# Products of zeros in the waits of the first 16-wide pairs, at the ends of the expert stages and at a stage head; the expert search in four pieces; one GpSimd split later

## The chip, the cores and the metric

The kernel runs on one core of a Trainium2 chip. The core has TensorE (PE; matrix products, its weight loads shown as PEld), VectorE (DVE), ScalarE (ACT), GpSimd (POOL) and SyncE (SP, which here only issues DMA). The metric is the device time of one execution in microseconds. TensorE's clock is granted at one of two levels, 1.2 or 2.4 GHz; the profile shows it as 0.50 or 1.00.

## The reference

Four layers on a stream x of 512 rows of 256 columns. Each layer adds an attention and then a feed-forward block, each on a normalised x. The parts that the change touches are the two expert layers and the last attention:

```python
x = x + _L0_ffn_ref(_layernorm(x), ...)      # experts, softmax scores
...
x = x + _L2_ffn_ref(_layernorm(x), ...)      # quantised gate/up/down
x = x + _L3_xattn_ref(_layernorm(x), ctx, ...)
x = x + _L3_ffn_ref(_layernorm(x), ...)      # experts, sigmoid scores

# an expert layer: best two of eight, plus a shared expert
scores = jax.nn.sigmoid(logits)              # L0: softmax
top_scores, sel_idx = jax.lax.top_k(scores, TOP_K)
y = sum over experts of silu(x W1) * (x W3) * weight, times W2

# the last attention: 16 heads, 16 wide
q = _qdq(x) @ _qdq(wq).T + bq
k, v = jnp.split(cond @ wkv.T + bkv, 2, axis=-1)
attn = softmax(einsum('bnhd,bmhd->bhnm', q, k) * scale)
out = _qdq(einsum('bhnm,bmhd->bnhd', attn, v)) @ _qdq(wp).T + bp
```

## The kernel before

It is one program of stages, each a block in which every engine has its own list of instructions; engines meet by semaphores, and a stage ends when all have ended. Nothing reorders the lists: the order of the code is the order on the engine.

`pe_stay_awake` issues products of zeros (128x512, bf16) into a PSUM bank that nobody reads. It computes nothing. Such products stand in many waits already.

**Expert stages** (`stage_moe`, once in the first layer and once in the last). The work is cut into U = 20 units: five pairs of experts times four tiles of 128 rows. In the last layer the shared expert stands alone in the first four units, with half as much work. TensorE's loop over s runs the gate and up products of unit s, the down products of unit s - 2 and the transposes of unit s - 1. ScalarE takes the silu and copies the transposed rows (hTa), VectorE multiplies the gate (`gate`, sb_h) and takes the low part of the transposed rows (`turned_low`, hTb), for which the down products wait. GpSimd splits the weights of the next pair into a high and a low part (`split_gate_up`, `split_down`, L741 and L742). VectorE also searches the two best of eight experts, `top2_find` behind unit 1's gate and unit 0's low part, and `top2_combine` one unit later; its last product fills sb_comb, the weights that the gates from unit 4 on read, and in the last layer ScalarE's silu too.

**The last attention** (`stage_l3_attention`). It runs 16 pairs n of heads (16 wide; L3_PAIRS), each in two halves. For each half TensorE makes the scores (L2244, for pair n + 2, two pairs ahead) and the same scores turned (L2281, for pair n); `turn_max` transposes the maxima that VectorE reduced (L2423, L2430), ScalarE copies these into the operand as rows (L2371) and takes the exponentials (L2382), and `values` (L2296) multiplies those by the values of the group of two pairs before. The first group has no values to multiply. SyncE loads the queries in eight slots (L2202), from code that waits for nothing but them. GpSimd splits the first weights of the following expert stage as soon as they are loaded.

**The second feed-forward stage**, `stage_l2_ffn`, starts with products for the keys of the last attention (`keys`), and then turns rows that VectorE has rounded.

## Time and profile before

| | |
|---|---|
| median of 3 runs | 1068.13 us |
| the runs | 1062.68, 1068.13, 1069.21 us |
| profiled execution | 1072.36 us, of which span 1070.6 us |
| mean granted clock of TensorE | 0.962 |
| TensorE busy | 981.4 us |
| VectorE, ScalarE, GpSimd busy | 755.2, 571.9, 319.7 us |

The span is the time from the first to the last instruction. A window row gives, for a stretch of the span, its length, the busy time of each engine and the granted clock. A timeline row gives an instruction's start and duration, its engine and line, and in brackets how long the engine stood idle before it and what released it. Durations of matrix products overlap: at the full clock 256 columns are issued about every 0.12 us, though one is shown as 0.28.

### The profile page before, as it was taken

The page shows a single profiled execution, that of the slowest core. Times are in us where ns is not written, and L with a number is a line of the kernel's source. Part 1 is how long each engine was busy: PE and PEld are TensorE (multiplying, and loading weights), DVE is VectorE, ACT ScalarE, POOL GpSimd, SP SyncE. Part 2 cuts the span into 40 slices and gives each one's busy share as a digit, 9 for nine tenths or more (in the row PEclk, how much of TensorE's full clock was granted, in tenths as well). Part 3 has the DMA queues.
Part 4 walks back from the last instruction along what each step waited for, and adds up shares of the span by engine and source line. Part 5 has one row for each costly group of instructions (what it writes and reads, how often), then busy time and mean ns, then how long its engine had stood idle before and what let it go on. Part 6 is the DMA issues. An engine that isn't in the chain of part 4 may idle for free. (4 is left out here: it accounts for less than half of the span.)

```text
span 1070.6 us, 18995 instructions
## 1 busy us (share of the span) xinstructions
PE 981.4 (92%) x6286; PEld 787.3 (74%) x6303; DVE 755.2 (71%) x2006; ACT 571.9 (53%) x1311; POOL 319.7 (30%) x353
## 2 busy tenths in 40 slices
PE   8899999989999888999999999999997778899887
PEld 5799998977984546787969697878785465455586
DVE  4777777776335458878787887888788886666453
ACT  2556565642222116676776767667674544556232
POOL 3423232146713003525343342525220000010361
PEclk9999999999998989999999999999999999659998
DMA  6110000002202141101110001101000432400210
GB/s 200 40 31 20 31 21 2 1 1 82 82 1 65 50 157 31 31 30 30 30 29 29 29 29 29 43 16 49 0 1 1 72 55 70 109 22 2 60 60 21
DMA packets 43544, 44.55 MB, mean 42 GB/s; under 512 B 5957, under 2 KB 39493, under 8 KB 43077
## 3 DMA queue, kind: packets, MB, share of 16 engines
q1 hardware_dynamic: 43480, 43.72, 14.4%
q8 instruction: 38, 0.62, 0.2%
q14 instruction: 26, 0.21, 0.1%
HBM read 38.30 MB, written 3.83 MB: 39 GB/s over the span
## 5 line engine op out<-in xcount | busy, mean ns | idle before, releaser
L1747 POOL TENSOR_TENSOR sb_late_hrs<-sb_late_hve,sb_mhalf 128x4 f32<-128x4 f32 x56 | 56.9, 1017 | 185.3 <-DVE sb_late_hve L1627 185.3
L190 DVE TENSOR_SCALAR sb_prob<-sb_prob,sb_rinv 128x512 f32<-128x512 f32 (+1 forms) x192 | 105.3, 590 | 3.4
L1494 ACT ACTIVATE sb_prob<-ps,sb_bias 128x512 f32<-128x512 f32 (+1 forms) x128 | 73.1, 578 | 53.5 <-DVE sb_bias L1634 53.5
L1462 ACT ACTIVATE sb_late_qxn<-ps,sb_late_hnb,sb_late_hrs 128x128 f32<-128x128 f32 x224 | 84.3, 464 | 22.1 <-POOL sb_late_hnb L1748 22.1
L201 PE MATMUL ps<-sb_ident,sb_prob 128*128 128x128 f32 x640 | 86.7, 275 | 6.0 <-DVE sb_prob L190 5.5
L138 PE MATMUL ps<-sb_zeros 128*128 128x512 bf16 x319 | 80.9, 406 | 11.8 <-PEq L1045 3.3
L99 POOL TENSOR_TENSOR sb_rstd<-sb_veps,sb_mhalf 128x4 f32<-128x4 f32 x9 | 9.1, 1008 | 257.3 <-DVE sb_veps L90 257.3
L201 PEld LDWEIGHTS ps<-sb_ident,sb_prob 128*128 128x128 f32 x640 | 74.6, 142 | 13.4 <-DVE sb_prob L190 7.1
L1295 PE MATMUL ps<-sb_late_kT,sb_late_qxT 128*128 128x512 f32 x128 | 62.7, 612 | 12.1 <-ACT sb_prob L1494 10.6
L138 PEld LDWEIGHTS ps<-sb_zeros 128*128 128x128 bf16 x327 | 32.8, 103 | 54.0 <-issue 25.6
L459 ACT ACTIVATE sb_l_probTa<-ps 128x512 fp32r<-128x512 f32 x64 | 34.7, 595 | 61.4 <-PE ps L201 61.4
L1633 DVE TENSOR_REDUCE sb_nmax<-ps 128x2 f32<-128x512 f32 (+1 forms) x64 | 61.0, 953 | 6.4 <-PE ps L1295 5.9
L224 PE MATMUL ps<-sb_late_probT,sb_late_v 128*128 128x256 f32 x256 | 60.6, 379 | 0.7 <-ACT sb_late_outb L1511 0.7
L1615 DVE BATCH_NORM_STATS2 sb_late_hst<-ps 128x6 f32<-128x128 f32 x224 | 49.8, 284 | 7.7 <-PE ps L1258 6.3
L224 PEld LDWEIGHTS ps<-sb_late_probT,sb_late_v 128*128 128x128 f32 x256 | 46.8, 190 | 9.9 <-issue 4.9
L2423 DVE TENSOR_REDUCE sb_l_nm<-ps 128x2 f32<-128x1024 f32 x32 | 39.0, 1222 | 21.0 <-PE ps L2244 21.0
L188 DVE RECIPROCAL sb_rinv<-sb_rsum 128x2 f32<-128x2 f32 x96 | 15.5, 162 | 53.4 <-ACT sb_prob L1494 34.1
L179 ACT ACTIVATE sb_prob<-ps,sb_bias,sb_l_rq 128x512 f32<-128x512 f32 x64 | 49.3, 782 | 6.4 <-DVE sb_bias L171 6.4
L1295 PEld LDWEIGHTS ps<-sb_late_kT,sb_late_qxT 128*128 128x128 f32 x128 | 21.7, 189 | 35.9 <-ACT sb_prob L1494 19.4
L167 DVE TENSOR_REDUCE sb_nmax<-ps 128x2 f32<-128x1024 f32 x32 | 39.1, 1222 | 10.4 <-PE ps L155 9.1
L1505 ACT ACTIVATE sb_late_probT<-ps 128x512 f32<-128x512 f32 x64 | 34.6, 599 | 20.3 <-PE ps L201 20.3
L2382 ACT ACTIVATE sb_l_pT<-ps 128x512 f32<-128x512 f32 x64 | 34.8, 595 | 19.0 <-PE ps L2281 18.8
(407 smaller groups left out, 2865.0 us busy)
## 6 DMA issues: line engine op xcount, KB each, us to landing
sb_wo<-in_l_wproj SPq DMA_DIRECT2D x16, 256.0 KB, 2.9
sb_l0e_gu<-in_l_gu SPq DMA_DIRECT2D x10, 352.0 KB, 3.8
sb_l_kst<-l_k_scratch SPq DMA_DIRECT2D x8, 400.0 KB
sb_l3e_gu<-in_l_gu SPq DMA_DIRECT2D x9, 256.0 KB, 3.0
sb_wq<-in_l_wq SPq DMA_DIRECT2D x4, 512.0 KB, 3.9
sb_wo<-in_l_wo SPq DMA_DIRECT2D x4, 512.0 KB, 3.9
sb_wq<-in_l_wq SPq DMA_DIRECT2D x8, 256.0 KB, 3.3
sb_wq<-in_l_wqx SPq DMA_DIRECT2D x8, 256.0 KB, 3.4
```

The lines of the kernel that those rows point to most:

```text
L138: e.matmul(m.ps[:, bank, :], m.zeros[:, 0:P], m.zeros[:, :], start=True, stop=True)
L167: ch(e.tensor_reduce(m.nmax[:, u % 2, :], m.ps[:, bank:bank + 2, 0:kc * P], AX_X, ALU.max, negate=True))
L179: last = e.activation(m.prob[:, u % 2, t, 0:kc * P], m.ps[:, bank + t, 0:kc * P], ACT.Exp, bias=m.bias[:, u % 2, t:t + 1], scale=scale if ...
L190: last = e.tensor_scalar(m.prob[:, u % 2, t, 0:kc * P], m.prob[:, u % 2, t, 0:kc * P], m.rinv[:, u % 2, t:t + 1], None, ALU.mult)
L201: last = e.transpose(m.ps[:, 4 + k // 2, at:at + P], m.prob[:, u % 2, t, k * P:(k + 1) * P], m.ident[:, :])
L224: last = e.matmul(m.ps[:, 7, 0:256], v(k), m.probT[:, u % 2, k * 256:(k + 1) * 256], start=(k == 0), stop=(k == kc - 1))
L1295: last = e.matmul(out, q[:, h, (2 * b + t) * P:(2 * b + t + 1) * P], k, start=True, stop=True)
L1462: last = e.activation(m.rows[:, j % 2, i * P:(i + 1) * P], m.ps[:, bank_of(f, first), i * P:(i + 1) * P], ACT.Identity, scale=m.hrs[:, j, ...
L1494: last = e.activation(m.prob[:, s % 2, t, 0:w], src, ACT.Exp, bias=m.bias[:, s % 2, t:t + 1], scale=SCORE_SCALE, accum_out=m.rsum[:, s % 2 ...
L1615: ch.step(e.bn_stats(m.hst[:, j, i, :], m.ps[:, bank_of(f, first), i * P:(i + 1) * P]))
L1633: ch(e.tensor_reduce(m.nmax[:, s % 2, :], src, AX_X, ALU.max, negate=True))
L1747: ch(e.tensor_tensor(m.hrs[:, j, :], m.hve[:, j, :], m.mhalf[:, 0:4], ALU.pow))
```

## The change

- Products of zeros are added: 4 ahead of the waits of the last two units of both expert stages; 10 behind the keys in the second feed-forward stage; 18 in the last attention, 3 ahead of pair 0's second scores, 1 ahead of the loop, 8 in pair 0 and 6 in pair 1.
- `top2_find` and `top2_combine` become four pieces (`top2_steps`): the maxima, their places, the first four comparisons, and the last four with the product. They follow units 0, 1, 2 and 3's gates, one each.
- GpSimd's split of the first weights of the last expert stage waits for all eight of VectorE's copies out of the attention (`l3_oe`).

```diff
+def top2_steps(e, ch, m, scores, first):
+    def largest():
+        for t in range(NT):
+            ch.step(e.max(m.top8[:, t, :], scores[:, t, :]))
+    def places():
+        ch.wait()
+        for t in range(NT):
+            ch.step(e.max_index(m.topi[:, t, :], m.top8[:, t, :], scores[:, t, :]))
+        ch.wait()
+        ch.step(e.tensor_copy(m.topf[:, :, :], m.topi[:, :, :]))
+    def hot():
+        ch.wait()
+        for t in range(NT):
+            ch.step(e.tensor_scalar(m.hot[:, t, :], m.iota[:, :], m.topf[:, t, 0:1], None, ALU.is_equal))
+    def combine():
+        ch.wait()
+        for t in range(NT):
+            ch.step(e.scalar_tensor_tensor(out=m.hot2[:, t, :], in0=m.iota[:, :], scalar=m.topf[:, t, 1:2],
+                                           in1=m.hot[:, t, :], op0=ALU.is_equal, op1=ALU.add))
+        ch.wait()
+        e.tensor_tensor(m.comb[:, :, first:first + EXPERTS], m.hot2[:, :, :], scores[:, :, :], ALU.mult)\
+            .then_inc(m.moe_comb, 1)
+    return largest, places, hot, combine
...
                 if s >= 2:
                     u = s - 2
                     i, t = divmod(u, NT)
+                    if s >= U:
+                        pe_stay_awake(e, m, 4, GATE_BANK[U % 2])
                     e.wait_ge(m.moe_hT_low, unit0 + u + 1)
...
                 if s >= 1:
                     turned_low(s - 1)
-                if s == 1:
-                    top2_find(e, ch, m, scores)
-                if s == 2:
-                    top2_combine(e, ch, m, scores, shared)
+                if s < NT:
+                    steps[s]()
+                if s == NT - 1:
                     e.wait_ge(m.moe_comb, k_stage + 1)
...
             for i in range(3):
                 keys(i)
+            pe_stay_awake(e, m, 10, 3)
             pe_turn(e, m, n_norm, m.xn2, lambda t: (m.l2f_xi, t + 1))
...
             for par in (1, 0):
                 scores(0, par)
-            pe_stay_awake(e, m, 10, L3_O)
+            pe_stay_awake(e, m, 13, L3_O)
             for par in (1, 0):
                 scores(1, par)
             e.wait_ge(m.l3_zero, 2)
             turn_max(0)
-            pe_stay_awake(e, m, 4, L3_O)
+            pe_stay_awake(e, m, 5, L3_O)
             for n in range(L3_PAIRS):
                 q = n // 2
                 beside = n + 2 if n + 2 < L3_PAIRS else None
                 turned_scores(n, 0, beside)
+                if q == 0:
+                    pe_stay_awake(e, m, 3, L3_O)
                 if n + 1 < L3_PAIRS:
                     turn_max(n + 1)
                 if q:
                     values(q - 1, n % 2 * 2)
+                else:
+                    pe_stay_awake(e, m, 3, L3_O)
                 turned_scores(n, 1, beside)
+                if n == 0:
+                    pe_stay_awake(e, m, 2, L3_O)
                 if q:
                     values(q - 1, n % 2 * 2 + 1)
...
             pool_norm(e, m, n_norm)
             e.wait_ge(m.l3_q_lo, 2)
+            e.wait_ge(m.l3_oe, 8)
             ahead.split_shared(e, m.pool)
```

The first place is TensorE in the last attention, from the second scores to the middle of pair 0. Line 138 is `pe_stay_awake`; before:

```order
L138 MATMUL ps<-sb_zeros 128x512 x10
L2244 MATMUL ps<-sb_l_kst,sb_l_qst 128x512 x4
L2267 MATMUL ps<-sb_ident,sb_sq 128x128 x2
L138 MATMUL ps<-sb_zeros 128x512 x4
L2281 MATMUL ps<-sb_l_qst,sb_l_kst 128x256
L2244 MATMUL ps<-sb_l_kst,sb_l_qst 128x512
L2281 MATMUL ps<-sb_l_qst,sb_l_kst 128x256 x2
L2244 MATMUL ps<-sb_l_kst,sb_l_qst 128x512
L2281 MATMUL ps<-sb_l_qst,sb_l_kst 128x256
L2267 MATMUL ps<-sb_ident,sb_sq 128x128 x2
```

The same place in the changed kernel, where the lines are 9 further down:

```order
L138 MATMUL ps<-sb_zeros 128x512 x13
L2253 MATMUL ps<-sb_l_kst,sb_l_qst 128x512 x4
L2276 MATMUL ps<-sb_ident,sb_sq 128x128 x2
L138 MATMUL ps<-sb_zeros 128x512 x5
L2290 MATMUL ps<-sb_l_qst,sb_l_kst 128x256
L2253 MATMUL ps<-sb_l_kst,sb_l_qst 128x512
L2290 MATMUL ps<-sb_l_qst,sb_l_kst 128x256 x2
L2253 MATMUL ps<-sb_l_kst,sb_l_qst 128x512
L2290 MATMUL ps<-sb_l_qst,sb_l_kst 128x256
L138 MATMUL ps<-sb_zeros 128x512 x3
L2276 MATMUL ps<-sb_ident,sb_sq 128x128 x2
L138 MATMUL ps<-sb_zeros 128x512 x3
```

The real products keep their order; the zeros stand ahead of the waits for sb_sq and for the exponentials, and behind the transposes.

The second place is VectorE in the last expert stage, from unit 1's gate on (sb_l3f_h is a gate, sb_l3f_hTb a low part). Before, with the find ahead of these rows:

```order
L688 CAST sb_topf<-sb_topi 128x32
L903 SCALAR_TENSOR_TENSOR sb_l3f_h<-ps,sb_comb,sb_l3f_silu 128x128
L914 TENSOR_TENSOR sb_l3f_hTb<-ps,sb_l3f_hTa 128x128
L694 TENSOR_SCALAR sb_hot<-sb_iota,sb_topf 128x8 x4
L697 SCALAR_TENSOR_TENSOR sb_hot<-sb_iota,sb_topf,sb_hot 128x8 x4
L700 TENSOR_TENSOR sb_comb<-sb_hot,sb_prob 128x4x8
```

And in the changed kernel:

```order
L691 CAST sb_topf<-sb_topi 128x32
L911 SCALAR_TENSOR_TENSOR sb_l3f_h<-ps,sb_comb,sb_l3f_silu 128x128
L922 TENSOR_TENSOR sb_l3f_hTb<-ps,sb_l3f_hTa 128x128
L696 TENSOR_SCALAR sb_hot<-sb_iota,sb_topf 128x8 x4
L911 SCALAR_TENSOR_TENSOR sb_l3f_h<-ps,sb_comb,sb_l3f_silu 128x128
L922 TENSOR_TENSOR sb_l3f_hTb<-ps,sb_l3f_hTa 128x128
L701 SCALAR_TENSOR_TENSOR sb_hot<-sb_iota,sb_topf,sb_hot 128x8 x4
L704 TENSOR_TENSOR sb_comb<-sb_hot,sb_prob 128x4x8
L911 SCALAR_TENSOR_TENSOR sb_l3f_h<-ps,sb_comb,sb_l3f_silu 128x128 x2
```

The gate of unit 3 and the low part of unit 2 now stand ahead of the last four comparisons and the product, and the gate of unit 4 directly behind them. The maxima have moved ahead of unit 1's gate too.

## Rows read from the trace of the kernel before

**Rows 1.** The page: busy us (share) xinstructions; granted clock in tenths, 40 slices.

```profile
PE 981.4 (92%) x6286; PEld 787.3 (74%) x6303; DVE 755.2 (71%) x2006; ACT 571.9 (53%) x1311; POOL 319.7 (30%) x353
...
PEclk9999999999998989999999999999999999659998
```

**Rows 2.** Windows: us, busy us of each engine (xinstructions), granted clock, DMA share, GB/s.

```profile
955.00:960.00 5.00, 5.00 (x31) 2.61 (x32) 2.85 (x5) 2.98 (x7) 0.00 (x0) 0.50 0.00 0
965.00:970.00 5.00, 4.72 (x49) 2.54 (x49) 3.95 (x6) 4.19 (x9) 0.00 (x0) 1.00 0.00 0
```

**Rows 3.** Timeline: start us, us, engine, line, operation, [idle before <-releaser]; TensorE, first pairs.

```profile
914.60 0.74 PE L2244 MATMUL ps<-sb_l_kst,sb_l_qst 50*128 50x512 f32 x4 [0.69 <-DMA sb_l_qst<-sb_l_qhl]
...
916.74 0.35 PE L2281 MATMUL ps<-sb_l_qst,sb_l_kst 50*128 50x256 f32 x1 [0.16 <-DVE sb_l_nm L2423]
...
918.19 0.44 PE L2267 MATMUL ps<-sb_ident,sb_sq 128*128 128x128 f32 x2 [0.72 <-DVE sb_sq L2430]
...
920.16 0.35 PE L2281 MATMUL ps<-sb_l_qst,sb_l_kst 50*128 50x256 f32 x1 [0.86 <-ACT sb_l_pT L2382]
...
923.58 0.55 PE L2281 MATMUL ps<-sb_l_qst,sb_l_kst 50*128 50x256 f32 x1 [0.41 <-ACT sb_l_pT L2382]
```

**Rows 4.** Timeline of TensorE: starts in pairs 3, 4, 11 and 15.

```profile
929.84 0.69 PE L2267 MATMUL ps<-sb_ident,sb_sq 128*128 128x128 f32 x2
...
934.78 0.69 PE L2267 MATMUL ps<-sb_ident,sb_sq 128*128 128x128 f32 x2
...
964.91 0.38 PE L2281 MATMUL ps<-sb_l_qst,sb_l_kst 50*128 50x256 f32 x1
...
978.60 0.74 PE L2281 MATMUL ps<-sb_l_qst,sb_l_kst 50*128 50x256 f32 x4
```

**Rows 5.** Timeline of SyncE's queue: the last loads of queries.

```profile
922.97 15.83 SPq L2202 DMA_DIRECT2D sb_l_qst<-sb_l_qhl  x24
```

**Rows 6.** Timeline: end of the first expert stage, next stage's head, and a third stage's.

```profile
317.38 0.38 PE L155 MATMUL ps<-sb_l0e_downa,sb_l0f_hTa 128*128 128x256 f32 x1 [1.17 <-DVE sb_l0f_hTb L914]
...
320.22 0.58 PE L155 MATMUL ps<-sb_l0e_downa,sb_l0f_hTa 128*128 128x256 f32 x1 [1.17 <-DVE sb_l0f_hTb L914]
...
324.97 6.93 PE L138 MATMUL ps<-sb_zeros 128*128 128x512 bf16 x20 [1.58 <-PEq L779]
...
328.11 1.38 DVE L93 TENSOR_SCALAR sb_xn<-sb_x,sb_mv,sb_rstd 128x256 f32<-128x256 f32 x4 [1.12 <-POOL sb_rstd L99]
...
359.46 4.48 PE L138 MATMUL ps<-sb_zeros 128*128 128x512 bf16 x20 [1.58 <-PEq L953]
```

**Rows 7.** Timeline of TensorE: the last unit's wait in the last expert stage.

```profile
1063.46 0.39 PE L155 MATMUL ps<-sb_l3e_downa,sb_l3f_hTa 128*128 128x256 f32 x1 [0.93 <-DVE sb_l3f_hTb L914]
```

**Rows 8.** Timeline of TensorE: head of the second feed-forward stage.

```profile
844.72 1.38 PE L112 MATMUL ps<-sb_ident,sb_xn 128*128 128x128 f32 x8 [2.36 <-DVE sb_xn L2054]
...
847.59 0.63 PE L1831 MATMUL ps<-sb_ksq,sb_late_xiT 128*128 128x256 bf16 x2
```

**Rows 9.** Timeline, last expert stage: TensorE's wait; VectorE; GpSimd.

```profile
1022.98 0.58 PE L155 MATMUL ps<-sb_l3e_downa,sb_l3f_hTa 128*128 128x256 f32 x1 [3.55 <-DVE sb_l3f_hTb L914]
...
1018.59 3.52 DVE L697 SCALAR_TENSOR_TENSOR sb_hot<-sb_iota,sb_topf,sb_hot 128x8 f32<-128x8 f32 x4
...
1023.12 0.61 DVE L903 SCALAR_TENSOR_TENSOR sb_l3f_h<-ps,sb_comb,sb_l3f_silu 128x128 f32<-128x128 f32 x2 [0.19 <-ACT sb_l3f_silu L860]
...
1018.47 1.28 POOL L742 TENSOR_TENSOR sb_l3e_gub<-sb_l3e_gu,sb_l3e_gua 128x512 fp32r<-128x512 f32 x1
```

**Rows 10.** Timeline, first expert stage: VectorE's comparisons and low part; TensorE's down products.

```profile
261.48 1.75 DVE L697 SCALAR_TENSOR_TENSOR sb_hot<-sb_iota,sb_topf,sb_hot 128x8 f32<-128x8 f32 x4
...
264.12 0.55 DVE L914 TENSOR_TENSOR sb_l0f_hTb<-ps,sb_l0f_hTa 128x384 fp32r<-128x384 f32 x1
...
268.21 0.28 PE L155 MATMUL ps<-sb_l0e_downa,sb_l0f_hTa 128*128 128x256 f32 x1
```

**Rows 11.** Windows: GpSimd's split in the middle of the pairs.

```profile
941.00:946.00 5.00, 4.73 (x30) 2.54 (x30) 3.38 (x6) 2.79 (x6) 3.62 (x4) 0.50 0.13 45
```

More of the change, by code:

```diff
@@ L676, in pe_logits @@
     last.then_inc(m.logits, 1)
-def top2_find(e, ch, m, scores):
-    for t in range(NT):
-        ch.step(e.max(m.top8[:, t, :], scores[:, t, :]))
-    ch.wait()
-    for t in range(NT):
-        ch.step(e.max_index(m.topi[:, t, :], m.top8[:, t, :], scores[:, t, :]))
-    ch.wait()
-    ch(e.tensor_copy(m.topf[:, :, :], m.topi[:, :, :]))
-def top2_combine(e, ch, m, scores, first):
-    for t in range(NT):
-        ch.step(e.tensor_scalar(m.hot[:, t, :], m.iota[:, :], m.topf[:, t, 0:1], None, ALU.is_equal))
-    ch.wait()
-    for t in range(NT):
-        ch.step(e.scalar_tensor_tensor(out=m.hot2[:, t, :], in0=m.iota[:, :], scalar=m.topf[:, t, 1:2],
-                                       in1=m.hot[:, t, :], op0=ALU.is_equal, op1=ALU.add))
-    ch.wait()
-    e.tensor_tensor(m.comb[:, :, first:first + EXPERTS], m.hot2[:, :, :], scores[:, :, :], ALU.mult)\
-        .then_inc(m.moe_comb, 1)
+def top2_steps(e, ch, m, scores, first):
[21 more added lines that the diff above has]
+    return largest, places, hot, combine
 def plan_experts(m, gu_w, down_w, alone):
@@ L917, in _ @@
             scores = m.prob8 if sigmoid else m.score8
+            steps = top2_steps(e, ch, m, scores, shared)
             if not sigmoid:
```

## The prediction

> **What bounds the kernel now.** I read the page first, for who is busy. TensorE is busy 92% of the span, no other engine over 71%, and the row of granted clocks holds one stretch far under full speed, two slices at 6 and 5 tenths, in the last sixth of the program, and 8 tenths in the last slice [rows 1]. So the time is TensorE's, and what is left besides its work is its waits and the time in which it runs at 1.2 instead of 2.4 GHz. The windows place the stretch: in the 16-wide pairs of the last attention TensorE is busy 5.00 of 5.00 us at a granted 0.50, and a few pairs later 4.72 of 5.00 us at 1.00 [rows 2]. The same code in the same loop runs at either clock.
>
> The timeline of TensorE shows how it came there. In the first pairs it stood idle 0.69 us for a load of queries, 0.16 and 0.72 us for VectorE, 0.86 and 0.41 us for ScalarE, 2.84 us in all [rows 3]. The clock fell amid those waits, at about 920.4, and the windows have it back between 960 and 965. A pair costs 4.94 us at the low clock (929.84 to 934.78) and 3.42 us at the full one (964.91 to 978.60, four pairs, 13.69 us) [rows 4]. At the full clock VectorE and ScalarE are close behind, 3.95 and 4.19 of 5 us [rows 2], so 3.42 us is also about the most that a clock can give there.
>
> **The change, part by part.**
>
> **Zeros in the first pairs.** 18 products of zeros are added: 3 and 1 ahead of pair 0, 8 in pair 0, 6 in pair 1. One costs 0.22 us (20 of them 4.48 us at the full clock [rows 6]), so 18 cost 4.0 us against 2.84 us of waits. That puts pair 2 (923.58) later by at most 1.2 us. But from 920.4 on the kernel before ran this piece at the low clock; with the full clock its own products are quicker by some 0.7 us, so I take 0.4 us later (both ends: 0 and 1.2). If the clock then stays up, pairs 2 to 10 take 9 x 3.42 = 30.8 us in place of 964.91 - 923.58 = 41.33 us [rows 3, 4]. That is **-10.5 + 0.4 = -10.1 us**. The other end is nothing (a rival below). Why I expect the clock to stay: with the zeros TensorE has almost no gap in the stretch in which it fell, and the pairs behind it, which get no zeros, repeat one pattern that held the full clock for the whole of pairs 11 to 15 [rows 4]. Loads are no limit: the last 24 loads of queries are issued from 922.97 to 938.80 [rows 5], while at the full clock pair 10, the first to ask for the last of them, starts at 924.0 + 8 x 3.42 = 951.3.
>
> One rule of the Trainium skill speaks against this term. "TensorE: Matmul & The Clock Gate" (Why this matters for your kernels) asks only that TensorE not stand idle for long between bursts; the longest wait here is 0.86 us, and the clock fell all the same. By that rule the zeros would guard against nothing and this term would be +1.2 us. The same page (A second HAM failure mode) tells of short gaps between groups that make the clock swing, which is what this trace looks like.
>
> **Zeros at the ends of the expert stages.** Each of the last two units gets 4 zeros, 0.88 us, in front of a wait of 1.17 us in the first layer and 0.93 us in the last [rows 6, 7], so they hide. If the cover were gone they would cost 0.9 us a unit. In the first layer the clock fell at the second wait: the first product takes 0.38 us in one unit and 0.58 us in the next. What hangs on it: the last nine products 1.1 us (a unit's products and transposes take 2.84 - 1.17 = 1.67 us at the full clock, the nine products some 1.1 of it, and twice that at half); the closing zeros 0.4 us; and the next stage's 20 zeros, 6.93 us where they take 4.48 us elsewhere, 2.45 us [rows 6]. The transposes behind them wait for VectorE's normalised rows, which end at 329.49; at the full clock the zeros end at 324.97 + 4.48 = 329.45, so nothing else takes the place. **-3.9 us** (ends: 0, if the clock falls at the boundary all the same, and -3.9). At the end of the last layer the clock is down again (8 tenths in the last slice [rows 1]), but no stage follows: some of the last products and the closing zeros, **-0.6 us** (0 to -0.9).
>
> **Ten zeros at a stage head.** In the second layer of feed-forward type TensorE waits 2.36 us for VectorE's rounded rows, and then runs at the low clock: two products of 256 columns take 0.63 us, where at the full clock a single one takes 0.38 and the next is 0.1 behind it [rows 8, 6]. Ten zeros, 2.2 us, fit the wait. Eight transposes, ScalarE's turn behind them and the first two gate products then come 1.2 us sooner: **-1.2 us** (ends: +0.2, -1.5).
>
> **The search in four pieces.** Before, the eight comparisons and the product that fills sb_comb stood in one block behind the low part of unit 1; now four follow it and the rest stand behind unit 2's, and whatever follows on VectorE waits for them. In the last layer TensorE stood idle 3.55 us for the block, whose four last comparisons took 3.52 us while GpSimd worked beside them (one of its operations lasts 1.28 us) [rows 9]. After: the late piece still falls into GpSimd's run and ends at about 1022.5. Behind it must follow ScalarE's part and VectorE's gate of unit 4, which before ended at 1023.12 + 0.61 = 1023.73, 1.4 us behind the block, and unit 3's low part, 0.3 us; so the down products of unit 3 start at 1022.5 + 1.7 = 1024.2. Before, 18 products and their transposes stood between 1022.98 and the same point less three: I count 1.9 us at the full clock, 1024.9, and 1026.4 at the low one. **-0.7 us, to -2.2 with the clock; I take -1.5.** In the first layer the block had no wait behind it, since three of its four comparisons ran ahead of GpSimd's (1.75 us in all) [rows 10]. Moved behind unit 2's low part (264.12 to 264.67, of which the next may overlap 0.4) they fall wholly into that run. With the price of the last layer, 3.52 + 0.20 us, they end at 268.0, and gate and low part of the next unit (0.61 as in the last layer, + 0.55) at 269.2 or a little later, and the down products stood at 268.21: **+1.3 us** (ends: 0 with 1.75 us, +1.7). In sum **-0.2 us**.
>
> The Trainium skill ("SBUF — State Buffer", Who interferes with whom) says that GpSimd and such VectorE operations take a port in turn, each for a whole instruction. By that rule the comparisons cost one GpSimd operation each as long as GpSimd runs, and the first layer loses the +1.7; these rows agree.
>
> **GpSimd's split later.** Four operations, 3.62 us, leave the middle of the pairs [rows 11] and now wait for VectorE's eighth copy, at the stage's end. What they cost VectorE there is already in the 41.33 us. They are needed only at the first gate product of the next stage, some 20 us on. They now lie beside VectorE's chain into the rounding, whose long operations read PSUM or reduce; the small ones may wait for one of them: **+0.2 us** (0 to +1.3). Queued behind them on GpSimd is only the next stage's work.
>
> **Sum:** -10.1 - 3.9 - 0.6 - 1.2 - 0.2 + 0.2 = -15.8 us. The profiled execution took 1072.36 us, so 1056.6. It lies 4.2 us over the median of the three runs; part of that can be the place at which the clock came back in the pairs, which this change takes out, part the profiling. I give 0.6 us for the latter: **1056 us**.
>
> **The rivals.**
> 1. The forecast: the clock holds through the pairs, 1050 to 1061 us. Chance 0.62.
> 2. The clock falls in the pairs all the same. What speaks for it: once down it did not rise through some 35 us in which TensorE had hardly a wait [rows 2], so the kind of work in the pairs may matter as much as the gaps, and that is unchanged. Then the term of -10.1 becomes +1.1 and the sum is -4.6: 1067.8, and 1061 to 1070 by the spread of the runs before. This is also what the first rule above would give. Chance 0.26.
> 3. Slower: TensorE's queue becomes longer at the low clock. If it falls in the zeros, 18 of them cost 7.7 us against 2.84 (+4.9), and if it stays down to the last pair, 5.5 more pairs lose 1.52 us each (+8.4). With the other terms (-5.7) that is 1080 us. It decides from the point where the clock is low at pair 0. Against it: it was full through all the products before. Chance 0.04.
> 4. The pairs gain, but the port is dearer: the search stalls 1.7 us in the first layer with no gain in the last, and the two boundaries lose their clock as before: 1072.4 - 10.1 - 1.2 + 1.7 + 0.4 = 1063. Chance 0.08.
>
> **How the numbers follow.** About 1% is what a measurement of this kernel tells from no change. Faster by over 1% means under 1057.4 us; about two thirds of the first case lies there, and a little of the fourth: 0.45. Slower by over 1% (over 1078.8) is the third: 0.04. Within 1%: 0.51. The range reaches from 1049 (the first case with the late execution's whole 4.2 us off and the better ends) to 1066, half of the second case.
>
> **What would show it.** In the profile after: granted clock 1.00 from 915 to the end of the pairs, the starts of the pairs 3.4 us apart; no wait over 0.4 us in the first two; the 20 zeros behind the first expert stage 4.5 us long; the first gate products of the second feed-forward stage under 0.5 us for two. In the first expert stage a wait of 1 to 2 us on VectorE ahead of unit 3's down products, where there was none, and in the last one a wait of some 2.7 us instead of 3.55. A clock of 0.50 in the pairs would make the prediction wrong by its largest term; no stall in the first layer would make the port's price wrong.

## The result and the profile after

| | before | after |
|---|---|---|
| median | 1068.67 us (4 runs) | 1053.65 us (4 runs) |
| lowest to highest | 1062.68 to 1072.56 | 1052.52 to 1056.28 |
| ratio, 95% interval | | 0.9891, 0.985 to 0.9932 |
| profiled execution, span | 1072.36, 1070.6 us | 1053.76, 1052.0 us |
| mean granted clock | 0.962 | 0.992 |

The changed kernel takes 15.0 us less in the median, and lies within the range of the forecast (1056 us, 1049 to 1066). The ratio with its interval says 7 to 16 us less, with four runs on either side. Run again beside 16 further runs of the kernel before, it was 13.7 us less (experiment 5). Here and below, medians and ratios leave out executions that took over 1.5% more than the fastest of their kernel: eight of the kernel before (two of them far off, at 1139 and 3330 us) and one of experiment 11. The page of the profile after, to be read beside [rows 1]: busy time, and the granted clock in 40 slices.

```profile
PE 972.2 (92%) x6347; PEld 781.2 (74%) x6347; DVE 752.4 (72%) x2006; ACT 571.5 (54%) x1311; POOL 319.6 (30%) x353
...
PEclk9999999999999999999999999999999999999999
```

No slice is under nine tenths of full speed any more. The windows of the first and of a late stretch of the pairs, after (length, busy us of each engine, granted clock, DMA share, GB/s), answer to [rows 2]:

```profile
915.00:920.00 5.00, 5.00 (x31) 2.56 (x30) 4.16 (x8) 3.89 (x9) 0.00 (x0) 1.00 0.57 130
...
955.00:960.00 5.00, 4.72 (x49) 2.52 (x46) 4.14 (x6) 4.04 (x9) 0.00 (x0) 1.00 0.02 3
```

The timeline of TensorE there, after, shows the added zeros (L138) and no wait behind any of them, then one of 0.51 us and pairs 3.4 us apart, from the third to the last. These answer to [rows 3, 4]:

```profile
914.95 0.82 PE L138 MATMUL ps<-sb_zeros 128*128 128x512 bf16 x3
916.01 0.81 PE L138 MATMUL ps<-sb_zeros 128*128 128x512 bf16 x3
917.42 0.61 PE L138 MATMUL ps<-sb_zeros 128*128 128x512 bf16 x2
918.87 0.82 PE L138 MATMUL ps<-sb_zeros 128*128 128x512 bf16 x3
919.75 0.81 PE L138 MATMUL ps<-sb_zeros 128*128 128x512 bf16 x3
921.73 0.35 PE L2290 MATMUL ps<-sb_l_qst,sb_l_kst 50*128 50x256 f32 x1 [0.51 <-ACT sb_l_pT L2397]
922.95 0.44 PE L2276 MATMUL ps<-sb_ident,sb_sq 128*128 128x128 f32 x2 [0.28 <-DVE sb_sq L2445]
926.35 0.44 PE L2276 MATMUL ps<-sb_ident,sb_sq 128*128 128x128 f32 x2 [0.27 <-DVE sb_sq L2445]
...
963.97 0.44 PE L2276 MATMUL ps<-sb_ident,sb_sq 128*128 128x128 f32 x2 [0.28 <-DVE sb_sq L2445]
```

The first expert stage after: VectorE's last four comparisons, TensorE's new wait, the two last units with their zeros, and the next stage's 20 zeros and transposes [rows 6, 10]:

```profile
263.28 3.91 DVE L701 SCALAR_TENSOR_TENSOR sb_hot<-sb_iota,sb_topf,sb_hot 128x8 f32<-128x8 f32 x4
...
268.68 0.39 PE L155 MATMUL ps<-sb_l0e_downa,sb_l0f_hTa 128*128 128x256 f32 x1 [1.19 <-DVE sb_l0f_hTb L922]
...
319.46 1.03 PE L138 MATMUL ps<-sb_zeros 128*128 128x512 bf16 x4
320.80 0.39 PE L155 MATMUL ps<-sb_l0e_downa,sb_l0f_hTa 128*128 128x256 f32 x1 [0.31 <-DVE sb_l0f_hTb L922]
324.17 4.48 PE L138 MATMUL ps<-sb_zeros 128*128 128x512 bf16 x20 [1.58 <-PEq L785]
328.48 1.04 PE L112 MATMUL ps<-sb_ident,sb_xn 128*128 128x128 f32 x8
```

The second feed-forward stage after [rows 8], then the last expert stage's search and the wait behind it [rows 9]:

```profile
839.67 2.32 PE L138 MATMUL ps<-sb_zeros 128*128 128x512 bf16 x10
842.20 1.09 PE L112 MATMUL ps<-sb_ident,sb_xn 128*128 128x128 f32 x8 [0.21 <-DVE sb_xn L2063]
844.47 0.39 PE L1839 MATMUL ps<-sb_ksq,sb_late_xiT 128*128 128x256 bf16 x2
```
```profile
1003.41 3.21 DVE L701 SCALAR_TENSOR_TENSOR sb_hot<-sb_iota,sb_topf,sb_hot 128x8 f32<-128x8 f32 x4
...
1008.54 0.39 PE L155 MATMUL ps<-sb_l3e_downa,sb_l3f_hTa 128*128 128x256 f32 x1 [2.73 <-DVE sb_l3f_hTb L922]
```

**A second reading, for all that follows.** Each execution comes with its span and its mean granted clock. From them its time at the low clock can be worked out: 2 x span x (1 - mean clock), since low is half. The profiled execution of before has 2 x 1070.6 x 0.038 = 81 us, that of after 17. Over the 21 executions of the kernel before that ran beside experiments 1 to 4, it went from 40 to 68 us, median 55, and a straight line through them rises by 0.35 us for each microsecond of it, from 1046.6 us at none. Over eight of the changed kernel it was 13 to 25 us, median 17, with 0.38 and 1047.3. By these lines the two kernels would take nearly the same time at the full clock, and (55 - 17) x 0.35 = 13 us goes with the clock. That is an estimate from a correlation, and the line of before is drawn out from 40 us down to none: its runs beside the later experiments give 0.31 and 0.29 us, and 1049.3 and 1049.6 us at none, which leaves some 2 us for other causes (one is found at the head of the last stage, experiment 9). And the profiled execution of before was no typical one: it had more time at the low clock than any of those 21, and than all but nine of the 45 of 1060 to 1085 us that ran beside experiments 5 to 12.

### The profile page after: what moved, and what is told of

Its sections match the earlier page's. It is cut to its first block and busy times, and to the rows that moved or that the text cites. A ratio compares the mean times of both kernels' runs of the same rounds, so it can differ in the third digit from the quotient of the medians.

```text
span 1052.0 us, 19098 instructions
## 1 busy us (share of the span) xinstructions
PE 972.2 (92%) x6347; PEld 781.2 (74%) x6347; DVE 752.4 (72%) x2006; ACT 571.5 (54%) x1311; POOL 319.6 (30%) x353
## 5 line engine op out<-in xcount | busy, mean ns | idle before, releaser
L138 PE MATMUL ps<-sb_zeros 128*128 128x512 bf16 x371 | 90.6, 394 | 11.3 <-PEq L1053 3.3
L138 PEld LDWEIGHTS ps<-sb_zeros 128*128 128x128 bf16 x371 | 36.1, 100 | 54.9 <-issue 21.2
L224 PEld LDWEIGHTS ps<-sb_late_probT,sb_late_v 128*128 128x128 f32 x256 | 47.7, 194 | 10.1 <-issue 4.9
L1519 ACT ACTIVATE sb_late_outb<-ps,sb_late_smg 128x256 bf16<-128x256 f32 x64 | 30.7, 479 | 22.4 <-PE ps L224 21.9
```

What stands on the lines that cost most here:

```text
L138: e.matmul(m.ps[:, bank, :], m.zeros[:, 0:P], m.zeros[:, :], start=True, stop=True)
L224: last = e.matmul(m.ps[:, 7, 0:256], v(k), m.probT[:, u % 2, k * 256:(k + 1) * 256], start=(k == 0), stop=(k == kc - 1))
```

## The experiments

Each was compared with the kernel before, run beside it. An interval that holds 1.000 tells no difference. "Low" is the median of the time at the low clock.

| | median (runs) | lowest to highest | ratio to before, 95% | low |
|---|---|---|---|---|
| 1 before + pairs' zeros | 1063.09 (10) | 1057.4 to 1073.0 | 0.999, 0.9956 to 1.0023 | 37 |
| 2 after - pairs' zeros | 1061.37 (10) | 1057.4 to 1068.0 | 0.9956, 0.9926 to 0.9986 | 37 |
| 3 after, old search | 1055.24 (6) | 1053.2 to 1058.6 | 0.9905, 0.9872 to 0.9938 | 23 |
| 4 after, GpSimd behind the search | 1054.56 (4) | 1051.9 to 1055.6 | 0.9886, 0.9838 to 0.9934 | 29 |
| 5 after again | 1053.04 (4) | 1051.4 to 1056.3 | 0.9873, 0.982 to 0.9927 | 15 |
| 6 after, split early | 1055.35 (10) | 1054.0 to 1063.4 | 0.9907, 0.9877 to 0.9938 | 21 |
| 7 before + pairs' zeros + late split | 1059.20 (10) | 1055.1 to 1063.4 | 0.9921, 0.9887 to 0.9956 | 26 |
| 8 first better version | 1051.25 (4) | 1049.5 to 1054.7 | 0.9856, 0.9803 to 0.9909 | 16 |
| 9 after - zeros at stage ends | 1058.20 (9) | 1055.2 to 1061.6 | 0.9919, 0.9883 to 0.9956 | 23 |
| 10 after, 4 of the 18 | 1061.00 (10) | 1057.5 to 1066.7 | 0.9951, 0.9922 to 0.9981 | 38 |
| 11 before + late zeros | 1067.94 (9) | 1061.9 to 1077.8 | 1.0001, 0.996 to 1.0042 | 55 |
| 12 second better version | 1050.81 (6) | 1049.1 to 1052.7 | 0.9849, 0.981 to 0.9887 | 20 |

The kernel before stood at 1066.19 us beside 1 to 4, 1066.69 beside 5 to 8 and 1067.62 beside 9 to 12. Differences below are to experiment 5 as measured; each set against its own kernel before, those of 1 to 4 would be 0.5 us larger (more lost) and those of 9 to 12 0.9 us smaller.

### 1 and 2: the pairs' zeros alone, and all but them

```diff
-            pe_stay_awake(e, m, 10, L3_O)
+            pe_stay_awake(e, m, 13, L3_O)
...
+                if q == 0:
+                    pe_stay_awake(e, m, 3, L3_O)
```

> The kernel before with only the 18 products of zeros in the first pairs of the last attention (13 and 5 in place of 10 and 4, eight in pair 0, six in pair 1). Theory (waits): the fall of the clock hangs on the waits in those two pairs and on nothing else in the change. Between the two profiled executions the pairs gained 11.2 us, so this alone gives 1068.7 - 11.2 = 1057.5 us, with the granted clock 1.00 from about 915 to the end of the pairs and the pairs 3.42 us apart. Rival (elsewhere): the clock held because GpSimd's split left the pairs or because the earlier stages ran otherwise; then a stretch at 0.50 stays in the pairs and the time is 1067 to 1069 us.

> The changed kernel without those 18 products of zeros. Theory (waits): the clock falls in the first pairs as in the kernel before and stays down for some 40 us: 1053.7 + 11.2 = 1064.9 us. Rival (elsewhere): the other parts of the change hold the clock up, and the time stays at 1053 to 1055 us.

Alone they gave 3.1 us in the median, where 11 were expected, and by the ratio (0.999, up to 1.0023) that is not told from nothing. Taken out of the changed kernel they cost 8.3 us, and all ten executions without them (1057.4 us and more) lie above all eight of the changed kernel (1056.3 and less). Both theories miss the size: the zeros matter, and more in company than alone. The profiled execution of 1 held the full clock through the pairs, and is the fastest of the ten; others of the same kernel took up to 15 us more. Its timeline shows a place where TensorE waits three times as long as at the others (0.28 us), the one at which GpSimd splits the expert weights:

```profile
943.01 0.44 PE L2267 MATMUL ps<-sb_ident,sb_sq 128*128 128x128 f32 x2 [0.85 <-DVE sb_sq L2436]
```
```profile
939.16 1.04 POOL L741 TENSOR_TENSOR sb_l3e_gua<-sb_l3e_gu,sb_ones 128x512 fp32r<-128x512 f32 x1 [46.91 <-DMA sb_l3e_gu<-in_l_gu]
```

In kernel 2 the waits are those of [rows 3], and the clock falls behind them, but here it is back after some 10 us, not 40 (windows; granted clock third from the end):

```profile
920.00:925.00 5.00, 4.51 (x25) 2.81 (x27) 3.33 (x5) 3.64 (x8) 0.00 (x0) 0.50 0.47 109
925.00:930.00 5.00, 5.00 (x35) 2.49 (x32) 2.79 (x4) 3.02 (x7) 0.00 (x0) 0.57 0.60 149
930.00:935.00 5.00, 4.72 (x46) 2.41 (x44) 4.42 (x7) 4.25 (x9) 0.00 (x0) 1.00 0.21 48
```

So the length of the stretch at the low clock is not the kernel's. Four of the kept profiles have the waits of pair 0 open (before, and experiments 2, 10 and 11). The clock fell behind them in all four, and came back after some 41, 10, 14 and 17 us; in the ten profiles with all 18 zeros it held. From its first products for the keys to the next stage's zeros, the last attention took 107.6, 97.9, 98.6 and 103.1 us in the four (the last with 12 zeros of its own), against 96.4 in the changed kernel: without zeros in the pairs at all it was 1.5 us more in one execution and 11.2 in another. In experiments 2 and 10 the head of the next stage is longer too, by 1.7 and 3.7 us (experiment 9), so their whole loss is not the pairs'.

### 3: the search in two blocks again

```diff
-                if s < NT:
-                    steps[s]()
+                if s == 1:
+                    steps[0]()
+                    steps[1]()
+                if s == 2:
+                    steps[2]()
+                    steps[3]()
```

> The changed kernel with the search of the experts in two blocks again, behind units 1 and 2, as in the kernel before. Theory (port): in the first layer three of the last four comparisons run ahead of GpSimd's again, 1.75 us in place of 3.91, the new wait of 1.19 us on VectorE goes away and the stage gets some 1.4 us shorter; in the last layer the wait ahead of the first down products goes from 2.73 back to 3.55 us, 0.8 us longer: together -0.6, 1053.1 us. Rival (no port, only work moved): the first layer keeps its loss and the last layer loses 0.8 us: 1054.5 us.

In the first layer the port theory holds: the four comparisons take 1.75 us again and TensorE's wait is gone. In the last one the old wait is back, and the clock behind it is low (the first product takes 0.58 us):

```profile
263.71 1.75 DVE L701 SCALAR_TENSOR_TENSOR sb_hot<-sb_iota,sb_topf,sb_hot 128x8 f32<-128x8 f32 x4
```
```profile
1005.84 0.58 PE L155 MATMUL ps<-sb_l3e_downa,sb_l3f_hTa 128*128 128x256 f32 x1 [3.54 <-DVE sb_l3f_hTb L922]
```

The time is 2.2 us more than in experiment 5, not 0.6 less. In the profiled execution the last stage took 61.0 us from the first router product to the end, against 57.5; the first stage took 1.5 us less, once its opening zeros (slower there by a low clock, 6.16 us for 4.48) are set equal. That nets the same 2.0 us. Of the 3.5 us lost only 0.8 is the wait itself; the clock behind it is the larger part. Other profiles bear this out: behind a wait of 3.54 to 3.66 us at this place the clock fell in all five that have it (before and experiments 1, 3, 7, 11), behind one of 2.73 to 2.75 us in one of five (experiment 9; not in after, 2, 5, 6). The intervals of the two ratios overlap, so by the times alone the 2.2 us are no more than likely.

### 4: GpSimd behind the search

```diff
+                if i == 2:
+                    e.wait_ge(m.moe_comb, k_stage + 1)
                 if i >= 2:
                     e.wait_ge(m.moe_gu, unit0 + NT * (i - 1))
```

> The changed kernel, in which GpSimd waits for the end of the expert search (moe_comb) before it splits the weights of the third pair, in both expert stages. Theory (port): the last comparisons fall outside GpSimd's run and take 1.7 to 1.9 us in place of 3.91 (first layer) and 3.21 (last); the waits behind them, 1.19 and 2.73 us, shrink by as much, to none and about 1.2; 2.6 us less: 1051.1 us. Rival (the comparisons are slow for a reason of their own): they still take 3 to 4 us, the waits stay, and the time is 1053.7 us, or up to 2 more if the later split makes the gate products of the third pair wait for their weights.

The port theory is shown, more sharply than it was put: with GpSimd held back the same comparisons take 0.63 us in both layers, and neither wait is left. VectorE and GpSimd of this kernel, first layer:

```profile
267.15 0.63 DVE L701 SCALAR_TENSOR_TENSOR sb_hot<-sb_iota,sb_topf,sb_hot 128x8 f32<-128x8 f32 x4
```
```profile
268.09 1.36 POOL L747 TENSOR_TENSOR sb_l0e_gua<-sb_l0e_gu,sb_ones 128x704 fp32r<-128x704 f32 x1 [10.65 <-PE ps L155]
```

The last stage shrank from 57.5 to 54.7 us, 2.8 us. The time did not: its four executions had 23 to 32 us at the low clock. In the profiled one these stretches lie in stages that the edit doesn't touch, or ahead of its places (at 254 to 258 and 1000 to 1005 us). Why there were more of them stays open; four executions are few.

### 5 and 6: the changed kernel again, and with the split back in the pairs

```diff
             e.wait_ge(m.l3_q_lo, 2)
-            e.wait_ge(m.l3_oe, 8)
             ahead.split_shared(e, m.pool)
```

> The changed kernel itself, on the chip on which the following ones run. Both theories: near the 1053.65 us of its first runs, with some 17 us at the low clock (two times the span times one less the mean granted clock).

> The changed kernel with GpSimd's split of the first expert weights back in the middle of the pairs (no wait for VectorE's eighth copy). Found so far: the pairs' zeros alone gave 3.1 us, the rest alone 4.8, and both together some 12.5. Theory (the split is the second hazard): GpSimd's 3.6 us in the pairs slow VectorE, TensorE waits 0.85 us there as in the kernel with the zeros alone, and in a part of the executions the clock falls at that place: the 4.6 us that neither part has alone are lost, 1058.3 us median, with executions up to 1065. Rival (the split costs only its wait): 0.6 us, 1054.3 us, and no execution over 1058.

Between the two: 2.3 us more, where the theory wanted 5 and the rival 0.6. The profiled execution has the wait (0.74 us, below) and keeps its clock; the attention takes 96.9 us in place of 96.4, the rival's price. Nine of ten executions lie between 1054.0 and 1056.6 us, and the tenth at 1063.4 with 47 us at the low clock. That fits the hazard of the theory, but only the mean clock of that execution is known, not where it fell; in both kept profiles with all the zeros and the early split (1 and 6) the clock held through the pairs. The two intervals overlap, so neither the 2.3 us nor the hazard is shown.

```profile
946.63 0.44 PE L2276 MATMUL ps<-sb_ident,sb_sq 128*128 128x128 f32 x2 [0.74 <-DVE sb_sq L2445]
```

### 7: the pairs' zeros and the late split

The edits shown under 1 and 6 (there taken away), on the kernel before.

> The kernel before with the 18 products in the first pairs and the later split, and nothing else of the change. Theory (the split is the second hazard): 1063.1 - 4.6 = 1058.5 us, and the executions lie closer together than those of the zeros alone (1057.4 to 1073.0). Rival (the split costs only its wait, and the interaction is with other parts): 1062.5 us, with the same spread.

7.5 us less than before, against 3.1 for the zeros alone: near what the theory wanted, and its spread is half as wide (8 us against 15). The two intervals only just touch, so that the later split helps is likely; that it does so by keeping the clock up in the pairs is argued, since no trace shows a fall there with the split early. Together the two edits of the last attention make up somewhat more than half of the change.

### 9: no zeros at the ends of the expert stages

```diff
-                    if s >= U:
-                        pe_stay_awake(e, m, 4, GATE_BANK[U % 2])
```

> The changed kernel without the four products of zeros in each of the last two units of both expert stages. Theory (every wait is a chance): the waits of 1.17 and 0.93 us are back, and in a part of the executions the clock falls at the end of the first expert stage, as in the profiled execution of before, where it cost 3.9 us, but not in all of them (in the kernel with the pairs' zeros alone the same wait stood and the clock stayed): between 0 and 3.9 + 0.6 us more, some 2 us in the median, 1055 us. Rival (the forecast's term as it stood): the full 4.4 us in the median, 1057.4 us. A third case, no effect: 1053 us.

5.2 us more than in experiment 5 (4.2 if each is set against its own kernel before): more than the theory's 2, about the rival's 4.4. But the profiled execution shows nothing lost where the zeros stood. The clock did not fall at the end of the first expert stage, though the 1.17 us waits are back:

```profile
322.16 0.39 PE L155 MATMUL ps<-sb_l0e_downa,sb_l0f_hTa 128*128 128x256 f32 x1 [1.17 <-DVE sb_l0f_hTb L920]
325.53 4.48 PE L138 MATMUL ps<-sb_zeros 128*128 128x512 bf16 x20 [1.58 <-PEq L785]
```

Nor at the end of the last: its last two units have waits of 0.94 and 0.93 us, keep the full clock and follow each other as in the profile of after. The last stage is 1.1 us longer all the same (58.6 against 57.5 us from the first router product), because the clock fell behind the wait on the search, which this edit doesn't touch and which held it in after and experiment 5 (timeline and windows of kernel 9):

```profile
1011.48 0.39 PE L155 MATMUL ps<-sb_l3e_downa,sb_l3f_hTa 128*128 128x256 f32 x1 [2.75 <-DVE sb_l3f_hTb L920]
```
```profile
1012.00:1014.00 2.00, 2.00 (x12) 2.00 (x11) 0.42 (x1) 0.38 (x1) 1.74 (x3) 0.56 0.25 88
1014.00:1016.00 2.00, 2.00 (x14) 2.00 (x12) 0.45 (x2) 0.63 (x2) 0.91 (x2) 0.59 0.00 0
```

Another 1.7 us lie at its head: VectorE's four normalisations take 3.85 us beside GpSimd's split, which starts as soon as its weights land; in experiment 5 GpSimd waited 0.7 us longer for them, and the four were done in 2.13 us. VectorE and GpSimd of kernel 9, then of experiment 5:

```profile
991.31 3.85 DVE L93 TENSOR_SCALAR sb_xn<-sb_x,sb_mv,sb_rstd 128x256 f32<-128x256 f32 x4 [1.12 <-POOL sb_rstd L99]
991.56 1.06 POOL L747 TENSOR_TENSOR sb_l3f_gua<-sb_l3e_gu,sb_ones 128x512 fp32r<-128x512 f32 x1 [0.28 <-DMA sb_l3e_gu<-in_l_gu]
```
```profile
992.22 2.13 DVE L93 TENSOR_SCALAR sb_xn<-sb_x,sb_mv,sb_rstd 128x256 f32<-128x256 f32 x4 [1.12 <-POOL sb_rstd L99]
993.16 1.04 POOL L747 TENSOR_TENSOR sb_l3f_gua<-sb_l3e_gu,sb_ones 128x512 fp32r<-128x512 f32 x1 [0.97 <-DMA sb_l3e_gu<-in_l_gu]
```

The four take 1.38 to 3.12 us in the seven profiles of kernels that have all three groups of zeros, and 3.84 to 4.96 us in the seven of kernels that lack one of them or most of it. In SyncE's queue the issues of the two gate loads or of the two down loads take 1.75 to 2.35 us together in the first seven, and 0.94 to 0.97 in the others. What makes them longer was not tried; no trace ties it to the clock. Of the 4 to 5 us, then, 1.7 is found at the head and 1.1 behind the search; that the zeros guard their own waits was not seen in this trace. The fall that they are meant to prevent shows in two of the five profiles with the 1.17 us waits (before and experiment 11, where the 20 zeros behind take 6.93 and 6.95 us; not 1, 7, 9).

### 10: four of the 18

```diff
-                if q == 0:
-                    pe_stay_awake(e, m, 3, L3_O)
...
-                else:
-                    pe_stay_awake(e, m, 3, L3_O)
...
-                if n == 0:
-                    pe_stay_awake(e, m, 2, L3_O)
```

> The changed kernel with four of the 18 added products in the pairs: 13 in place of 10 and 5 in place of 4 ahead of the loop, none within it. The waits of 0.72, 0.86 and 0.41 us in pairs 0 and 1 are open again. Theory (short waits close to each other are what makes the clock fall there): nearly all of the pairs' gain goes, 1060 to 1062 us as without any of the 18 (1061.4). Rival (the fall hangs on the longest single gap ahead of the loop, the 0.69 us for the load): the gain stays, 1053 to 1054 us.

As the theory wanted: 1061.0 us, the same as with none of them (1061.4). In the profiled execution 2.2 us of the loss lie in the attention, and 3.7 at the head of the next stage, which took 11.6 us to the first router product in place of 7.9. The waits at the load and ahead of the loop are closed, those of 0.72 and 0.87 us in pair 0 stand, and the clock falls behind them (profiled execution, windows):

```profile
913.77 0.44 PE L2276 MATMUL ps<-sb_ident,sb_sq 128*128 128x128 f32 x2 [0.72 <-DVE sb_sq L2439]
915.74 0.55 PE L2290 MATMUL ps<-sb_l_qst,sb_l_kst 50*128 50x256 f32 x1 [0.87 <-ACT sb_l_pT L2391]
```
```profile
910.00:915.00 5.00, 4.11 (x26) 2.22 (x25) 3.99 (x7) 2.57 (x6) 0.00 (x0) 1.00 0.63 168
915.00:920.00 5.00, 3.82 (x19) 3.02 (x20) 3.91 (x5) 4.03 (x9) 0.00 (x0) 0.53 0.41 96
```

### 11: zeros once the clock is low

```diff
+                if n == 4:
+                    e.wait_ge(m.l3_p, 16)
+                    e.wait_ge(m.l3_oe, 1)
+                    pe_stay_awake(e, m, 12, L3_O)
```

> The kernel before with 12 products of zeros ahead of pair 4's values, in the middle of the stretch at the low clock; they stand in no wait. Theory (once low, the pairs' own work does not bring the clock back, a dense run of full products does): in the profiled execution the clock is back at 1.00 right behind the zeros, near 940 instead of 961; the zeros cost 2.7 us at the full clock, some 4 at the low one, and four to five pairs gain 1.52 us each: 1063 to 1066 us. Rival (the clock comes back when it will): it is still at 0.50 for a while behind the zeros, and their whole cost is added: 1069 to 1071 us. Should the clock not be low at pair 4 in the profiled execution, it tells nothing.

The profiled execution reads as the theory: 11 of the zeros take 3.53 us, where by an estimate from [rows 6] (20 in 4.48 us, and twice that at half the clock) all at the full clock would take 2.5 and all at the low one 4.7, so the clock came back amid them, at about 941:

```profile
938.46 3.53 PE L138 MATMUL ps<-sb_zeros 128*128 128x512 bf16 x11 [0.22 <-ACT sb_l_pT L2386]
```
```profile
935.00:940.00 5.00, 4.78 (x25) 2.45 (x23) 3.12 (x5) 2.92 (x6) 0.00 (x0) 0.50 0.22 50
940.00:945.00 5.00, 4.72 (x37) 2.12 (x35) 1.67 (x4) 1.75 (x4) 0.00 (x0) 0.95 0.39 111
```

But the clock also comes back by itself, sometimes after 10 us, and the median shows no gain (1067.94 beside 1067.62). One trace doesn't settle what brings it back.

### 8 and 12: a better version

Both add to the changed kernel what experiment 4 did, and zeros in TensorE's remaining long waits, at four places (the first expectation says five). The first in the second feed-forward stage, and the second where it differs from the first (the third attention):

```diff
+            e.wait_ge(m.l2f_sT_out, 1)
+            pe_stay_awake(e, m, 8, TURN_BANK)
             turn_sums(1)
...
+                if last:
+                    for _ in range(12):
+                        e.matmul(m.ps[:, 0, :], m.zeros[:, 0:P], m.zeros[:, :], start=False, stop=False,
+                                 skip_group_check=True)
                 turn(n0, 7)
```

> The changed kernel with GpSimd's third pair of weights split behind the search (which took both waits on the search away, 1.19 and 2.73 us), and with products of zeros in five of TensorE's remaining waits: 8 ahead of the second scores of the first layer (wait 2.27 us), 10 ahead of the last turned probabilities of the third attention (3.11), 8 and 7 in the second feed-forward stage (2.28 and 1.97). Theory (each wait of over some 2 us is a chance that the clock falls): the time at the low clock goes from 28.5 to some 15 us, and at 0.35 us for each that is 4.7 us: 1054.6 - 4.7 = 1049.9 us. Rival (the clock falls wherever it will): the time at the low clock stays at 28 us, and the time at 1054 to 1055 us.

> As best1, but the zeros ahead of the last turned probabilities of the third attention are added to an accumulating bank (12 of them, 2.7 us) and wait for nothing. In best1 they waited 2.06 us for ScalarE's copy first, so the wait stood, the clock fell behind it, and the zeros came on top: the transposes behind started at 826.50 instead of about 824.0. Theory (a chance less, and 1.8 us of late zeros gone): 1051.25 - 1.8 = 1049.4 us, and less than 16 us at the low clock. Rival (the time at the low clock is as it is, and the zeros were hidden by other work anyway): 1051 us.

In the first, the zeros of the third attention stood behind a wait for a bank and came too late, as 12's expectation says; in the second they follow at once, and of the 3.11 us wait 0.52 is left:

```profile
816.42 2.54 PE L1407 MATMUL ps<-sb_zeros 128*128 128x512 bf16 x11
819.48 1.09 PE L201 MATMUL ps<-sb_ident,sb_prob 128*128 128x128 f32 x8 [0.52 <-DVE sb_prob L190]
```

1051.25 and 1050.81 us: ratios of 0.9856 and 0.9849 against 0.9873 for the change. That is some 2 us less, near the 2.8 us that experiment 4 took out of the last stage; but the intervals overlap, so it is likely, not shown, and the time at the low clock (16 and 20 us) is no less than the change's 15 to 17. In 12's profile the waits they stand in are at most 0.55 us, and the clock falls at other places (near 240 to 245, 379 to 382 and 832 to 840 us). For these zeros the theory of a chance per wait isn't borne out.

## Why the prediction was right, and where not

**The pairs (-10.1).** By the two traces this was right and 1.1 us short: the stage went from 107.6 us (892.61 to 1000.23) to 96.4 (890.17 to 986.60), a gain of 11.2, after paying 0.6 for the zeros (0.4 was forecast; pair 2's start moved from 923.58 to 921.73, 1.85 us, while the work ahead had come 2.46 us sooner). The mechanism was right too: the clock fell behind the open waits in all four profiles that have them, and with all the zeros in none of ten. As the size of these zeros' effect on the kernel's time it was wrong: alone they give 3.1 us in the median, not told from nothing, and in company 8.3, of which 1.7 in the trace lies at the head of the next stage. The step that failed is "that is -10.5 + 0.4": it took the 41 us stretch of one execution [rows 2] for the kernel's, and three others had 10 to 17 us of it. Its mean clock of 0.962 stands against a median of 0.974 over the 21 runs beside experiments 1 to 4.

**The split (+0.2).** This step failed in its sign, as far as is known. I wrote that what it costs VectorE in the pairs "is already in the 41.33 us". Only the low clock's price was: there the pair with the split took 5.28 us (939.72 to 945.00) in place of 4.94, with a wait of 0.27 us on the maxima where the pairs beside it had none. At the full clock the wait is 0.74 to 0.85 us in place of 0.28 (experiments 1, 6), and the stage 0.5 to 0.6 us longer. The medians moved by more, 2.3 us (6) to some 4.4 us (7 against 1, each to its own before), each at the edge of what the runs can tell; a chance of a fall at this wait would explain it, but no trace shows one. At its new place VectorE's instructions have the durations that they had before: it cost nothing.

**Ends of the expert stages (-3.9, -0.6).** In the two traces the first came out at 3.8 us: the stage was 0.57 us late at its last units and 3.26 us early at the next transposes (331.74 to 328.48). The fall it removes is again one of chance (two of the five profiles with the wait have it). The second came out at 0.8 us: from the last unit's first down product to the end 7.1 us before and 6.3 after, but also 6.3 in experiment 9, without the zeros. Without these zeros the time is 4.2 to 5.2 us more, but in the trace none of that lies at their places: 1.7 lies at the unforecast place below and 1.1 behind the search. So the terms fit the two traces, and as effects of these zeros they are not shown.

**The head (-1.2).** 1.1 us in the trace, some 20 us into the stage: the wait went from 2.36 to 0.21 us, and the two products behind take 0.39 in place of 0.63. A fall later in the stage gave it back (892.61 to 890.17 is 2.44 us, against 2.53 at the stage's start). The ten zeros were not tried by themselves.

**The search (-0.2).** First layer +1.3, measured +1.5 (82.36 us against 80.90 in experiment 1's trace), by the mechanism named: 3.91 us for the comparisons inside GpSimd's run. Last layer -1.5: the wait is 2.73 us as forecast (2.7), and the half clock behind it is gone in four profiles of five. The stage took 57.5 us from the first router product to the end in place of 60.7, 3.2 us less, of which 0.8 is its end. Undoing the search costs 2.2 us net in the median, more than the sum of -0.2, though by the times alone that is only likely.

By the Trainium skill ("SBUF — State Buffer", Who interferes with whom) the port is held for whole instructions. These traces agree: 3.91, 3.21 and 0.63 us for the same four comparisons, with GpSimd beside them and without; and in the profile of after the last of the four lasts from 265.47 to 267.18 us, just as long as the GpSimd operation beside it (265.47 to 267.17).

By the Trainium skill ("TensorE: Matmul & The Clock Gate", Why this matters for your kernels) the idle gaps to avoid between bursts of products are longer ones than any in these pairs. Experiment 10 goes against it as a sufficient rule, with no wait over 0.87 us in pair 0 and the clock at 0.53 behind it.

**What was not in the sum.** 1.75 us at the head of the last expert stage, where the four normalisations went from 3.84 to 2.10 us. And the allowance of 0.6 us for an untypical profile, which was some 4 to 6 us: the median of before was 1068.7 us in the result and 1066.7 beside experiment 5, against the profiled 1072.36. The forecast came within 2.4 us since these errors offset each other: the span lost 18.6 us (1070.6 to 1052.0) where 15.8 were summed, and the median moved by 14 to 15. That it came so near is in part luck.

The second rival, that the clock falls in the pairs all the same, did not come about in any kept profile with all the zeros, with the split early or late.

## What to carry to other kernels

Read the granted clock of every execution, not of the profiled one alone: where the runs of a kernel spread by 1%, work out the time at the low clock of each and see whether it explains the spread before a term of the sum is taken from one trace. Waits of under 1 us close to each other can be enough for the clock to fall, and how long it then stays low differs from one execution to the next; the medians of such edits did not add up here, so test each with the others in place and with many runs. Compare the stages one by one in the traces too: part of what an edit seems to cost can lie in a stage that it doesn't touch, as at the head of the last stage here. And a row taken at the low clock hides what a neighbour costs at the full one.

## What the runs showed of the hardware

- The clock falls behind the same wait in some executions only. Scores behind a wait of 2.27 us at 28.7 us ran at the full clock in the profile of after, and at a granted 0.59 from 28 to 32 us in that of experiment 4, with the same code (timeline of after, then of experiment 4).

```profile
28.71 0.47 PE L155 MATMUL ps<-sb_l_kTa,sb_l_qTa 128*128 128x512 f32 x1 [2.27 <-ACT sb_prob L179]
```
```profile
28.74 0.77 PE L155 MATMUL ps<-sb_l_kTa,sb_l_qTa 128*128 128x512 f32 x1 [2.29 <-ACT sb_prob L179]
```

- Behind a wait of 3.54 to 3.66 us at one place the clock fell in five profiles of five, behind one of 2.73 to 2.75 us at the same place in one of five, and behind a last wait of 1.17 us at the end of the first expert stage in two of five. Behind waits of 0.72 and 0.86 us within 2.5 us of each other it fell in four of four.
- Four small VectorE comparisons take 0.63 us, and 3.91 us beside GpSimd's operations of 1.36 and 1.70 us. Four normalisations of 256 columns take 2.10 to 2.13 us without GpSimd beside most of them, and 3.85 us with it.
- A microsecond at the low clock goes with 0.29 to 0.38 us of time, by lines through four sets of 8 to 23 executions, and not with 0.5. In the pairs the rows say why: at the full clock a pair still takes 3.42 us, not half of 4.94, since VectorE and ScalarE are close behind.
